# Mixers: the operand stacks sent from SBUF to SBUF, the gates in two column tiles, and another order of all work

**Profiler page.** How to read it: one execution, slowest core, us unless ns; L and a number is a source line. 1 busy time by engine, 2 the same in 40 slices (tenths; PEclk the granted TensorE clock), 3 DMA queues, 4 the chain that set the end, 5 groups by cost and what they waited for, 6 DMA issues and landing times. The chain is left out here.

```text
span 554.2 us, 9470 instructions; the slowest of 8 cores (543.6 to 554.2 us)
## 1 busy us (share of the span) xinstructions
PE 428.0 (77%) x3467; PEld 244.6 (44%) x3467; DVE 345.4 (62%) x715; ACT 243.5 (44%) x478; POOL 202.8 (37%) x240
## 2 busy tenths in 40 slices
PE   4306566686979999999999879999997863974574
PEld 2103334343433444544334369778885730452133
DVE  0302886789776778686673228998996439643712
ACT  0115665725657658756446514443442310611141
POOL 3136667733351342222000008988889010001001
PEclk9755576759989999999999959999997975796587
DMA  8286443646425131121300064112111020011000
GB/s 160 69 254 199 138 125 76 171 112 221 127 56 144 42 98 47 60 71 35 88 3 2 1 162 118 39 38 59 38 50 40 20 66 1 5 26 30 1 1 10
DMA packets 40470, 41.59 MB, mean 75 GB/s; under 512 B 4444, under 2 KB 33870, under 8 KB 40040
## 3 DMA queue, kind: packets, MB, share of 16 engines
q1 hardware_dynamic: 38328, 38.13, 25.3%
q10 hardware_dynamic: 2096, 2.85, 1.5%
HBM read 32.82 MB, written 6.49 MB: 71 GB/s over the span
## 5 line engine op out<-in xcount | busy, mean ns | idle before, releaser
L1159 DVE TENSOR_REDUCE m_mx<-m_ring 128x2 f32<-128x512 f32 x128 | 81.8, 684 | 32.2 <-PE m_ring L1310 30.9
L1054 ACT ACTIVATE m_E<-m_Sc 128x1024 f32<-128x1024 f32 x64 | 62.1, 1023 | 35.3 <-PE m_Sc L1338 35.1
L435 PE MATMUL c_L<-held_c_phi,c_xT 128*128 128x128 f32 x512 | 64.7, 282 | 0.7 <-ACT c_xT L311 0.7
L435 PEld LDWEIGHTS c_L<-held_c_phi,c_xT 128*128 128x128 f32 x512 | 63.4, 198 | 3.5 <-ACT c_xT L311 1.1
L332 ACT ACTIVATE c_E<-c_L 128x1024 f32<-128x1024 f32 x32 | 32.8, 1025 | 52.6 <-PE c_L L444 50.6
L369 DVE TENSOR_REDUCE c_M<-c_L 128x128 bf16<-128x1024 f32 x32 | 38.7, 1208 | 17.6 <-PE c_L L435 17.6
L999 ACT ACTIVATE m_W<-m_W,m_bs 128x128 f32<-128x128 f32 (+1 forms) x128 | 46.1, 445 | 2.5 <-POOL m_W L917 2.5
L293 POOL TENSOR_TENSOR c_half_sum<-c_E 128x512 f32<-128x512 f32 x32 | 40.5, 1266 | 17.5 <-ACT c_E L332 15.8
L1310 PE MATMUL m_ring<-m_maskq,held_identb 128*128 128x512 bf16 x128 | 40.5, 399 | 0.0
L917 POOL TENSOR_TENSOR m_W<-m_W,m_future 128x1024 f32<-128x1024 f32 x16 | 37.4, 2358 | 8.0 <-DMA m_W<-gates_g_dram 8.0
L1338 PE MATMUL m_Sc<-m_maskk,held_identb 128*128 128x512 bf16 x128 | 38.8, 384 | 0.0
(11 more groups left out here) (293 smaller groups left out, 788.6 us busy)
## 6 DMA issues: line engine op xcount, KB each, us to landing
m_W<-gates_g_dram SPq DMA_DIRECT2D x8, 1024.0 KB, 7.1
m_b_parts<-m_bparts SPq DMA_DIRECT2D x16, 256.0 KB, 3.6
c_We<-in_c_W SPq DMA_DIRECT2D x16, 256.0 KB, 2.8
m_bq<-m_b_parts SPq DMA_DIRECT2D x32, 96.0 KB
m_bk<-m_b_parts SPq DMA_DIRECT2D x32, 96.0 KB
m_a_parts<-m_aparts SPq DMA_DIRECT2D x32, 64.0 KB, 1.8
m_aq<-m_a_parts SPq DMA_DIRECT2D x32, 48.0 KB
m_ak<-m_a_parts SPq DMA_DIRECT2D x32, 48.0 KB
```

The source lines that it names most:

```text
L435: mm = pe.matmul(L[:, u % RING, b, :], xT[:, b, tt * P:(tt + 1) * P], phi[:, c * P:(c + 1) * P], start=b % 4 == 0, stop=True, skip_group_c ...
L1054: act.activation(E[:, (2 * g + kt) % 4, :, :], Sc[:, i, :].rearrange("p (j q) -> p j q", j=GJ), ACT.Exp, scale=SCALE).then_inc(pair_free[i ...
L1159: dve.tensor_reduce(mx[:, qt, col:col + 2], src.rearrange("p (c k) -> p c k", c=2), AX.X, ALU.max).then_inc(done, 1)
```

**Old kernel.**

- median of 3 runs: 555.24 us (552.11 to 556.01)
- the profiled execution: 556.03 us
- span of its slowest core, core 1: 554.2 us
- spans of the 8 cores: 543.6 to 554.2 us, granted clock 0.845 to 0.865
- busy over the span: PE 428.0, DVE 345.4, ACT 243.5, POOL 202.8 us

**Task.**

```python
# mixer a: mLSTM, 8 heads, q and k of 8, v of 16 channels per head
i, f = cap(x @ Wi.T + bi), cap(x @ Wf.T + bf)     # cap(t) = 15 * tanh(t / 15)
m = maximum(f + m_prev, i)                        # a scan over the tokens
C = exp(f + m_prev - m) * C + exp(i - m) * outer(k, v)
h = (q * 8 ** -0.5) @ C / (maximum(abs(q @ n), exp(-m)) + 1e-6)
x = layernorm(x + (sigmoid(x @ Wog.T) * headnorm(h)) @ Wout.T)
# mixer b: cross-attention, 16 heads of 8 channels, on a context
s = where(mask == 0, -inf, q @ k.T / 8 ** 0.5)    # 256 x 256 per head
x = layernorm(x + softmax(s) @ v @ wo.T + bo)
# then a soft mixture of experts (c), and in the second layer d, e, f
```

**Change tried.** The parts no longer pass through DRAM: each part is sent from its SBUF tile to the rows of the stack that hold it, one transfer per slot, 12 for each sequence in either mixer (one more in mixer b fills rows with zeros), as soon as that part is there. A stack is now a pair of full halves of 64 rows, with two rows of 8 at zero or at the maxima. ScalarE makes single copies of the parts where it made double ones. GpSimd clears the stacks once at the start. The gates are projected as two groups of 32 rows in two column tiles. ScalarE stores the maxima of the gates and loads those of sequence 0; the causal mask of sequence 0 is added by VectorE. The masks of mixer b are made later. All STARTS and PACE are new, and FIRST places the stack of sequence 0 ahead of the gates.

```diff
             for k in range(2):
-                mm = pe.matmul(G[:, k, :], self.wg[:, k, b, :], xT[:, b, :], start=b == 0, stop=b == B - 1)
+                for b in (i, i + B // 2):
+                    rows = slice(32 * (2 * b // B), 32 * (2 * b // B) + 32)
+                    mm = pe.matmul(G[rows, k, :], self.wg[:, k, b, rows], xT[:, b, :], start=i == 0,
+                                   stop=i == B // 2 - 1, skip_group_check=True)
...
+        act.wait_ge(self.g_done, 1)
+        act.dma_start(self.g_dram, self.g[:, :]).then_inc(self.stored, 16)
...
-    def store(self, sp):
-        sp.wait_ge(self.g_done, 1)
-        sp.dma_start(self.g_dram, self.g[:, :]).then_inc(self.stored, 16)
...
+PAIRED = {"q": (0, 0, 0, 1, 1, 2), "k": (0, 1, 2, 0, 1, 0)}
+def spread_part(eng, parts, dst, which, part, full, slots=range(HD)):
+
+    for slot, c in enumerate(PAIRED[which]):
+        if c == part and slot in slots:
+            eng.dma_start(dst[slot:P:HD].rearrange("p h n -> p (h n)"), parts[:, part, :]).then_inc(full, 16)
...
 STARTS = {
-    "g.masks0": 0, "g.project0": 133.3, "g.scan0": 360.2, "a.qk0": 371.6, "a.split0": 409, "a.split1": 423.8,
...
+    "g.loads0": -382.5, "g.clear0": 494.8, "g.project0": 196.3, "g.scan0": 434.4, "a.qk0": 381.9, "a.split0": 395.9,
...
+    "g.turn0": 458.7, "g.masks0": 690.6, "g.x0": 688.9, "a.decay0": 607.3, "a.gates0": 680.8, "a.decay1": 664.7,
...
+FIRST = {
+    "a.qk0": -265.3, "a.split0": -144.3, "a.split1": -120.0, "a.split2": 89.1, "a.send0": 24.9, "a.send1": 64.2, "a.send2": 304.5,
+}
...
-                for n in range(1, B // 2):
+                for n in (2, 1, 3):
                     load_xT(n)
...
-                def store_a(b, n):
-                    sp.wait_ge(a_parts_done, b + 1)
...
-                def load_a(b, n):
-
-                    sp.wait_ge(a_stored, 64 * (b + 1))
...
+                def send_a(b, n):
+
+                    if n == 0:
+                        if b < 2:
+                            sp.wait_ge(zeroed, 4)
+                        need(sp, p_done, 4 * (b - 1))
+                        settle(sp, spare)
+                    sp.wait_ge((a_first, a_middle, a_parts_done)[n], b + 1)
+                    for which, dst, rows in (("q", aq, slice(0, HALF)), ("k", ak, slice(HALF, P))):
+                        spread_part(sp, aparts[rows], dst[b % 2], which, n, a_stack_in[b % 2])
+
+                def send_b(b, n):
+
+                    if n == 0:
+                        if b < NB:
+                            sp.wait_ge(zeroed, 5 + 2 * NB)
+                        else:
+                            wait_pair_free(sp, "b.key3", b - NB, ".1")
+                        settle(sp, spare)
+                        sp.dma_start(bq[b % NB][ONES_ROW:P:HD].rearrange("p h n -> p (h n)"), none[:, :])\
+                            .then_inc(b_stack_in[b % NB], 16)
+                    sp.wait_ge((b_first, b_middle, b_parts_done)[n], (2, 1, 1)[n] * (b + 1))
+                    for t, which, dst in ((0, "q", bq), (1, "k", bk)):
+                        spread_part(sp, bparts[:, t], dst[b % NB], which, n, b_stack_in[b % NB])
...
+                for t in (*aq, *ak):
+                    pool.memset(t[:], 0.0).then_inc(zeroed, 1)
                 pool.wait_ge(consts, 3)
+
+                def clear(b, n):
...
+                    for t in (none, *bq, *bk):
+                        pool.memset(t[:], 0.0).then_inc(zeroed, 1)
...
-                        act.activation(bparts[:, 1:7:5, :], zu[:], ACT.Copy).then_inc(b_middle, 1)
-                        act.activation(bparts[:, 3, :], zu[:, 0, :], ACT.Copy).then_inc(b_again, 1)
+                        act.activation(bparts[:, :, 1, :], zu[:], ACT.Copy).then_inc(b_middle, 1)
...
+                def first_maxima(b, n):
+
+                    act.wait_ge(gates.stored, 16)
+                    g = gates.g_dram[rows_of(0), :].unsqueeze(0)
+                    act.dma_start(W[0][:, :, 0:S], g.broadcast_to([P, NH, S])).then_inc(g_in[0], 16)
...
+                def causal(b, n):
+
+                    if b:
+                        return
...
+                    dve.tensor_tensor(W[0][:, :, dst], W[0][:, :, src],
+                                      future[:, :].unsqueeze(1).broadcast_to([P, NH, P]), ALU.add)\
+                        .then_inc(arg_first, 1)
...
-                        pe.wait_ge(a_stack_in[b % 2], 16 * LOADS * (b // 2 + 1))
+                        pe.wait_ge(a_stack_in[b % 2], A_SENT * (b // 2 + 1))
...
-                            rows = slice(HALF * half, HALF * half + STACK)
+                            rows = slice(HALF * half, HALF * half + HALF)
```

More of the change, by code:

```diff
@@ L40 @@
 PAIRS = H // 2
-STACK = 6 * HD
-A_SLOTS, B_SLOTS = 5, 8
-WINDOW = 3
 SCALE = float(HD) ** -0.5
@@ L552, in project @@
         pe.wait_ge(self.w_in, 16)
-        for b in range(B):
-            if b % 2 == 0:
-                pe.wait_ge(xT_in[b // 2], 16)
+        for i in range(B // 2):
+            for b in (i, i + B // 2):
+                if i % 2 == 0:
+                    pe.wait_ge(xT_in[b // 2], 16)
             for k in range(2):
-                mm = pe.matmul(G[:, k, :], self.wg[:, k, b, :], xT[:, b, :], start=b == 0, stop=b == B - 1)
+                for b in (i, i + B // 2):
+                    rows = slice(32 * (2 * b // B), 32 * (2 * b // B) + 32)
+                    mm = pe.matmul(G[rows, k, :], self.wg[:, k, b, rows], xT[:, b, :], start=i == 0,
+                                   stop=i == B // 2 - 1, skip_group_check=True)
         mm.then_inc(self.projected, 1)
@@ L601, in keep @@
             dve.tensor_copy(dst[:], self.by_token(banks)[:, k]).then_inc(self.done, 1)
-STARTS = {
[12 rows of a table removed]
-}
-PACE = {"a": (0, 218.7, 386.1, 573.4, 787.9, 969.9, 1368.7, 1760.2),
-        "b": (0, 240.1, 473.2, 706.7, 946.2, 1237.7, 1478.2, 1716.8), "g": (0,)}
+PAIRED = {"q": (0, 0, 0, 1, 1, 2), "k": (0, 1, 2, 0, 1, 0)}
+ONES_ROW = 6
+PAIRED_IN = 16 * 6
+def spread_part(eng, parts, dst, which, part, full, slots=range(HD)):
+    for slot, c in enumerate(PAIRED[which]):
+        if c == part and slot in slots:
+            eng.dma_start(dst[slot:P:HD].rearrange("p h n -> p (h n)"), parts[:, part, :]).then_inc(full, 16)
+STARTS = {
[13 rows of a table added]
+}
+FIRST = {
+    "a.qk0": -265.3, "a.split0": -144.3, "a.split1": -120.0, "a.split2": 89.1, "a.send0": 24.9, "a.send1": 64.2, "a.send2": 304.5,
+}
+PACE = {
+    "a": (0, 201.2, 395.2, 574.7, 787.3, 978.4, 1368.1, 1760.0),
+    "b": (0, 240.4, 473.7, 708.6, 945.3, 1236.3, 1485.6, 1720.5),
+    "g": (0),
+}
 MIXER_PLAN = plan_of(" ".join(STARTS))
@@ L627 @@
 PAIR_USES = {"a.scores": [""], "b.key": [".0", ".1"]}
[L630 to L637, removed]
 class MixerOrder:
     def __init__(self, banks, pairs):
-        placed = sorted((start + PACE[op[0]][b], at, op, n, b)
+        placed = sorted((FIRST.get(f"{op}{n}", start) if b == 0 else start + PACE[op[0]][b], at, op, n, b)
                         for at, ((op, n), start) in enumerate(zip(MIXER_PLAN, STARTS.values()))
@@ L660, in mixers @@
     APAIRS = NH // 2
-    R = APAIRS * DQ
     EPS_H = 1e-6
@@ L664, in mixers @@
     NB, NW = 3, 3
-    LOADS = 8
+    A_SENT, B_SENT = 2 * PAIRED_IN, 2 * PAIRED_IN + 16
     with ExitStack() as ctx:
@@ L679, in mixers @@
         az, azu = sc.sb("az", [P, S]), sc.sb("azu", [P, S])
-        aparts = sc.sb("aparts", [P, A_SLOTS, S], BF16)
+        aparts = sc.sb("aparts", [P, PARTS, S], BF16)
         aq = [sc.sb(f"aq{i}", [P, APAIRS, S], BF16) for i in range(2)]
@@ L691, in mixers @@
         ht, nta = NormTiles(Scope(nc, ctx, "mh")), NormTiles(Scope(nc, ctx, "ma"))
-        a_dram = [nc.dram_tensor(f"m_a_parts{i}", (4, A_SLOTS, R, S), BF16).ap() for i in range(2)]
         bwq, bwk, bwv, bwo, bbo = (held[f"b_{n}"] for n in ("wq", "wk", "wv", "wo", "bo"))
@@ L701, in mixers @@
         z, zu = sc.sb("z", [P, 2, S]), sc.sb("zu", [P, 2, S])
-        bparts = sc.sb("bparts", [P, B_SLOTS, S], BF16)
+        bparts = sc.sb("bparts", [P, 2, PARTS, S], BF16)
+        none = sc.sb("none", [P, S], BF16)
         bq = [sc.sb(f"bq{i}", [P, PAIRS, S], BF16) for i in range(NB)]
@@ L713, in mixers @@
         ntb = NormTiles(Scope(nc, ctx, "mb"))
-        b_dram = [nc.dram_tensor(f"m_b_parts{i}", (2, B_SLOTS, HALF, S), BF16).ap() for i in range(NB)]
         bank_full = [sc.sem(f"bank_full{i}") for i in range(BANKS)]
@@ L722, in mixers @@
         g_in = [sc.sem(f"g_in{i}") for i in range(NW)]
-        (cleared, ones_set, masks, ctx_in, chain, a_rest, b_rest, a_middle, b_middle, b_again, a_parts_done, a_stored,
-         bs_done, arg_done, w_done, p_done, h_ve, h_rstd, h_done, opened, scaled, a_ve, a_rstd, a_x_done, b_parts_done,
-         b_stored, mrow, xres_done, b_ve, b_rstd, b_x_done, spare) = (
+        (cleared, ones_set, masks, ctx_in, chain, a_rest, b_rest, a_middle, b_middle, a_first, b_first, a_parts_done,
```

(98 more changed lines are left out.)

**Predicted.** TensorE was taken to bound the kernel from about 140 us, with waits before. A start about 14 us earlier, less 2 us taken back by other waits, gains 12 us: 543 us, 532 to 552 in 8 cases of 10.

**Outcome.** The edit saved 1.1% of the run time.

| | before | after |
|---|---|---|
| median of 4 runs each | 554.34 us (552.11 to 556.01) | 548.00 us (547.27 to 548.83) |
| ratio, with its 95% interval | | 0.9889 (0.9848 to 0.993) |
| mean over the 8 cores' spans, profiled execution | 547.7 us | 544.6 us |

The kernel is 6.3 us (1.1%) faster.

The account below looks back on a forecast made before the run.

Parts of the forecast that it names:

- TensorE bounds the later mixers, and an earlier start is passed on, less 2 us: Mixers: TensorE is the limit from about 140 us; of a start 14 us earlier, 12 us reach the end.
- About 14 us earlier at the first scores: Start of sequence 0: first scores meet their decays near 30 us, about 14 us earlier than before.
- the forecast 1%: Whole kernel: faster by over 1% with chance 0.82, within 1% 0.13, slower by over 1% 0.05.
- Projection ends near 12 us, scaling starts 7 us earlier: Gates: two column tiles halve the 8.61 us of projection; VectorE's scaling then starts about 7 us earlier.
- The maxima land at 25 to 28 us: Load of the gates' maxima: sets out near 18 us, is 7 to 10 us in flight, lands at 25 to 28.
- The masks out of the way: VectorE at the start: mixer b's masks, which held it until 18.02 us, no longer delay the gates' scaling.
- The causal mask on VectorE costs about 2.5 us instead of 4.64: Sequence 0's start: causal mask moved from GpSimd to VectorE, about 2.5 us instead of 4.64.
- the stack of sequence 0 is there by then: Sequence 0's start: its stack, sent ahead of the gates, is ready by the time the maxima land.
- the clearing may hold the biases a little: GpSimd at the start: clearing the tiles takes some 15 us, ends near 27 us and may slightly delay the biases.
- Stacks sooner, mostly hidden: Later sequences: stacks come a few microseconds sooner, mostly hidden behind TensorE, which has no less to do.
- The way to the other side: SyncE's queue delays stacks; TensorE idles 2.1 us more per sequence, 17 us in all, ending near 560 us; slower: chance 0.05.

**Why the prediction was right, and where it missed.**

**The cause.** The kernel became 6.3 us faster because sequence 0 gets through its start earlier, and nearly nothing else. Its first outputs came 4.7 us earlier on the mean of the cores (47.7 to 43.0 us) and the mixers ended 5.2 us earlier (315.2 to 310.0 us). In all eight kernels profiled the time from the first outputs to the mixers' end lay between 265.2 and 269.0 us, while the first outputs lay between 37.1 and 48.6. With the changes to the start put alone into the kernel before, stacks still through DRAM, the ratio was 0.9873 (0.9776 to 0.997), no worse than the full change's 0.9889 (0.9848 to 0.993), and the mixers ended 8.4 us earlier. With only the start held back by 5.3 us, in the kernel after with the masks early and the load of x late, the time rose by 6.0 us. The spans of the cores say the same. Their mean over the executions behind the ratios was 548.7 us before (12 executions) and 543.6 after (4), 5.1 us less; it rose from 541.0 us (4) to 546.2 (8) when the start was held back.

**Point by point.**

- *TensorE bounds the later mixers, and an earlier start is passed on, less 2 us.* Right in kind: the whole 4.7 us of the first outputs arrived. A further gain was not passed on in full: with the masks made early and x loaded late, the start came another 5.9 us earlier and the mixers ended 3.9 us earlier. That 2 us were lost there is the size of the forecast, but not shown to be its reason: with the same two edits and the start held back to 42.4 us the mixers still took 268.7 us from the first outputs on, against 267.0 in the kernel after.
- *About 14 us earlier at the first scores.* This is the term that was mis-sized: the first product of scores and decays came 7.7 us earlier (42.7 to 35.0 us), and the first outputs 4.7. It explains why the kernel came out at 548.0 instead of 543 us. The gain was 6.3 us where 12 were forecast, and it is the width of the range, 532 to 552 us, that took this in; the interval of the gain, 0.7 to 1.5%, also leaves open whether it is over the forecast 1%. The 7.7 us are 2.4 from the earlier maxima, 2.3 from the causal mask and about 3.0 because the product no longer stands for the first stack. Three parts of the sum missed:
  - *Projection ends near 12 us, scaling starts 7 us earlier.* It ended near 14.5 and the scaling started 3.4 us earlier (18.0 to 14.6 on the mean of the cores). The masks had held it back by 3.3 us on core 1, from which the forecast was made, but by 1.7 on the mean. The 32 matmuls in two column tiles took 6.16 us (core 7) instead of 8.61 (core 1), not half, and began 1.1 us later, since the second group needs a later part of the input. At the same pace the tiles do halve the work: pairs started every 0.43 us, as single matmuls had before. But the single ones went at this pace only from 7.24 to 10.28 us and then started about every 0.22 us, while the pairs stayed at 0.43 us from 8.32 to 13.42, most of their time. The granted clock reads 1.00 in all these stretches; what sets the moment of the faster pace was not tested.
  - *The maxima land at 25 to 28 us.* They were usable at 30.7 us. What missed is when their load set out, 21.5 and not 18: the scaling was 2.6 us later than forecast, and from there to the load it took 6.8 us instead of 6. The flight of 9.2 us lay within the 7 to 10 forecast, but it could have been shorter: the 1 MB load of x was issued at nearly the same moment, and with x put behind the maxima it took 6.1 us, and the first product came at 32.1 us. In the kernel before the load had taken 9.0 us, with x issued 1.5 us ahead of it, so a flight read from there holds this wait. The Trainium skill, DMA: Bandwidth & Descriptors, section "Issuing engines are not separate DMA queues", says that transfers from ScalarE's and SyncE's queues run on the same 16 DMA engines and interleave; by that rule, moving the load to ScalarE's queue could save only the time to issue it, and the trace agrees: 9.2 us beside x, 6.1 us without it.
  - *The masks out of the way.* The change puts them between the two score products of sequence 0, and the forecast gave this no price. On four of eight cores the two larger ones took 5.06 us instead of 0.76, and on a fifth all three took 5.1 us, because GpSimd's causal addition for sequence 1 had started just before; on cores 0, 4 and 5, where the masks were finished before the addition began, they took 0.76. With the masks made earlier, the step from first product to first outputs was 5.6 us on every core instead of 9.3 to 9.6 on five. The Trainium skill, SBUF — State Buffer, section "SBUF: two separate sides", describes a port pair that VectorE (in its two-port modes, or with two inputs in SBUF) and GpSimd share, an exclusive lock that whoever starts first holds for its whole instruction. The trace agrees: on the cores where GpSimd's two additions began during the first, small mask operation they took 4.87 to 5.11 us instead of 4.67, and VectorE's next two operations took 5.06 instead of 0.76.
- *The causal mask on VectorE costs about 2.5 us instead of 4.64; the stack of sequence 0 is there by then; the clearing may hold the biases a little.* Right. The mask took 2.36 us. The scores were on TensorE at 21.69 us and the biases at 25.60, both ahead of the maxima at 32.53 on that core.
- *Stacks sooner, mostly hidden.* Right as far as the stages show. Without the traffic through DRAM (HBM reads 32.82 to 23.38 MB, writes 6.49 to 0.20) the mixers behind the first outputs took 267.0 us instead of 267.5; with the new start and the old stacks and order it was 268.0 us, with the old start and the new stacks and order 265.2, so the sends and the order were worth 1.0 and 2.3 us.
- *The way to the other side: 512-byte pieces and in-order waits leave TensorE idle.* The size of this was wrong, the kind was not. No loss of 2.1 us per sequence is to be seen, but one such wait exists: with the masks early and x late, ScalarE (on core 7) stood 5.56 us until the sends of sequence 1 had landed, before it could take up the outputs of sequence 0. On the mean of the cores it took them up 4.2 us after they were ready there, 4.2 us also with the start held back, and 1.2 us in the kernel after. It is the likeliest reason for the 2 us not passed on; it was seen in the traces and not removed in a run.

**What stays open.** The direct sends and the new order were not separated from each other. Together, with the old start, they gave one time, 550.91 us, below the 552.47 us that was the lowest of the kernel before beside it, while the mixers ended 1.4 us earlier; one execution cannot tell whether they are worth more than that. The links of the start were changed together: what the column tiles, ScalarE's queue and VectorE's causal mask are worth each is read from the profiles and was not run alone.

**What to carry to other kernels.**

Where the steady part of a pipeline is full, look at the first item's chain: here 267 us of mixers followed it like a train, and moving 16 MB less through DRAM, with a new order of the work, changed them by half a microsecond. When a load is the last link of that chain, look at what is issued beside it, on any queue, and put it behind; a flight time read from a trace holds its neighbours' share too. And when work is moved into a gap, see what the neighbour engine runs in that gap: a free slot between two steps of the critical chain is the worst place for it.

**What the runs showed of the hardware.**

- Two VectorE operations of 128x512 (bf16 from int32) took 0.76 us or 5.06 us, by whether GpSimd's two additions of 128x1024 (4.87 us) started after or just before them. Other VectorE operations are caught in the same way: on core 1 of the kernel after, two steps of the head norm, begun 0.4 us behind such additions, took 4.43 us together, where one takes 0.35 us at its fastest.
- Two matmuls of 32 columns side by side in column tiles started every 0.43 us at first, the pace at which single ones of 64 columns had started in the kernel before; the projection as a whole fell only from 8.61 to 6.16 us, because the single ones had come to about 0.22 us after 3.0 us of work and the pairs left 0.43 us only after 5.1.
- A send of one part (64 partitions of 512 bytes) to 16 rows within SBUF cost 0.58 us of SyncE's queue and landed after about 2 us; 12 of them per sequence, in the new order, left the mixers behind the first outputs as long as they were (267.0 us, 267.5 before).
- A 1 MB load that spreads 8 rows over 128 partitions took 6.1 us with the next 1 MB load behind it and 9.2 us with one issued about 1.5 us ahead of it.
